# Transposing softmax weights and normalised tiles by DMA in place of TensorE, with the product with the values one step later

## The diff under test

Tiles 0 to 7 are turned by TensorE as before, with the copies out of `pT` on ScalarE and VectorE. Tiles 8 to 31 and all 33 sets of softmax weights are turned by DMA transposes, SBUF to SBUF, 256 KB each, issued by SyncE in order with its loads and stores. For tiles 8, 16 and 24 a second, smaller transpose fills the duplicate columns at the ring's end. `attend(i)` moves from the end of step i to step i+1, behind that step's first two dense groups; q and k come ahead of v in a step; one `fc` filler group moves from step 29 to the end.

```diff
-FILL = {28: 2, 29: 4, 30: 3, 31: 3, 32: 3}
+FILL = {28: 2, 29: 3, 30: 3, 31: 3, 32: 3}
...
-        now = [("v", i + 4, nh) for nh in range(2)] if i + 4 < NA else []
-        if s + 1 < NS:
-            now += [("qk", s + 1, 4 * j + h) for h in range(4)]
+        now = [("qk", s + 1, 4 * j + h) for h in range(4)] if s + 1 < NS else []
+        now += [("v", i + 4, nh) for nh in range(2)] if i + 4 < NA else []
         now += [("fc", 0, fc + k) for k in range(FILL.get(i, 0))]
...
+def turned(t):
+
+    return (t - 8) // 2 + 1
...
+        def xn_ready(s):
+            if s < 2:
+                E.wait_ge(v_xt, 4 * s + 4)
+            else:
+                E.wait_ge(d_tx[0], 16 * turned(4 * s + 2))
+                E.wait_ge(d_tx[1], 16 * turned(4 * s + 3))
+
...
-        def turn_weights(i):
-            E.wait_ge(v_pw, i + 1)
-            if i + 7 < NT:
-                E.wait_ge(v_xt, i + 8)
-            else:
-                E.wait_ge(a_pt, i)
-            for h in range(NH):
-                mm = E.transpose(pT[:, 128 * h: 128 * (h + 1)], A["pw"][:, 128 * h: 128 * (h + 1)], eye)
-            mm.then_inc(p_t, 1)
-
         def attend(i):
-            E.wait_ge(a_pt, i + 1)
+            E.wait_ge(d_tp[i % 2], 16 * (i // 2 + 1))
...
         for i in range(NA):
-            for g in BEFORE[i]:
+            for g in BEFORE[i][:2]:
                 dense(g)
-            turn_weights(i)
+            if i > 0:
+                attend(i - 1)
+            for g in BEFORE[i][2:]:
+                dense(g)
             if i + 1 in EARLY:
                 scores(i + 1)
             for g in AFTER[i]:
                 dense(g)
-            if i + 8 < NT:
-                turn_xn_tile(i + 8)
-            attend(i)
             if i + 1 < NA and i + 1 not in EARLY:
                 scores(i + 1)
-        for g in LAST:
+        dense(LAST[0])
+        attend(NA - 1)
+        for g in LAST[1:]:
             dense(g)
 
...
-        def take_weights(i):
-            E.wait_ge(p_t, turn_p(i))
-            if i >= 2:
-                E.wait_ge(p_o, i - 1)
-            w0 = 1024 * (i % 2)
-            E.activation(A["pwT"][:, w0: w0 + 1024], pT[:], AF.Copy).then_inc(a_pt, 1)
 
...
         def normalise(t):
             mv = A["mv"][:, 4 * (t % 2): 4 * (t % 2) + 4]
             E.wait_ge(a_rs, t + 1)
-            if t >= 2:
-                E.wait_ge(p_t, turn_xn(t - 2))
+            if 2 <= t < 10:
+                E.wait_ge(p_t, t - 1)
+            elif t >= 10:
+                E.wait_ge(d_tx[t % 2], 16 * turned(t - 2))
+                if t % 8 == 2:
+                    E.wait_ge(d_td, 16 * (t // 8))
...
             if i > 0:
-                E.wait_ge(p_t, turn_p(i - 1))
+                E.wait_ge(d_tp[(i - 1) % 2], 16 * ((i - 1) // 2 + 1))
...
-            if i + 8 < NT:
-                take_xn(i + 8)
...
+        def load_xn(s):
+            E.dma_start(A["xnc"][:, 4096 * (s % 2): 4096 * (s % 2) + 4096], xn_sc[s, :, :]).then_inc(d_xn[s % 2], 16)
+
+        def store_xn(s):
+            if s < 2:
+                E.wait_ge(v_xt, 4 * s + 4)
+            else:
+                E.wait_ge(d_tx[0], 16 * turned(4 * s + 2))
+                E.wait_ge(d_tx[1], 16 * turned(4 * s + 3))
+            E.dma_start(xn_sc[s, :, :].rearrange("p (k c) -> p k c", k=8),
+                        xnT[:, :, 512 * (s % 2): 512 * (s % 2) + 512]).then_inc(d_xs[s % 2], 16)
+
+        def turn_xn(t):
+
+            s, c0 = t // 4, 512 * (t // 4 % 2) + 128 * (t % 4)
+            n = dup_width(s)
+            if t % 4 == 0:
+                E.wait_ge(p_d, done_with(("v", 4 * (s - 1), 1)))
+                E.wait_ge(d_xs[s % 2], 16 * (s // 2))
+            xnb = A["xnb"][:, C * (t % 2): C * (t % 2) + C]
+            E.dma_start_transpose(xnT[:, :, c0: c0 + 128], xnb).then_inc(d_tx[t % 2], 16)
+            if t % 8 == 0:
+                E.dma_start_transpose(xnT[:, :, 1024: 1024 + n], xnb[0:n, :]).then_inc(d_td, 16)
+
+        def turn_weights(i):
+            E.wait_ge(v_pw, i + 1)
+            if i >= 2:
+                E.wait_ge(p_o, i - 1)
+            w0 = 1024 * (i % 2)
+            E.dma_start_transpose(A["pwT"][:, w0: w0 + 1024].rearrange("p (h c) -> p h c", h=NH),
+                                  A["pw"][:]).then_inc(d_tp[i % 2], 16)
+
+        for t in range(1, 10):
             if t == 5:
                 E.dma_start(A["bo"][:], bout_d).then_inc(d_bo, 16)
-            if t + 3 < NT:
+            E.wait_ge(v_xn, t + 1)
+            if t >= 8:
+                turn_xn(t)
+            load_x(t + 3)
+            if t % 4 == 0:
+                store_xn(t // 4 - 1)
+        for i in range(NA):
+            turn_weights(i)
+            t = i + 9
+            if 10 <= t < NT:
                 E.wait_ge(v_xn, t + 1)
+                turn_xn(t)
+            if 10 <= t < NT - 3:
                 load_x(t + 3)
-            if t % 4 == 0 and t > 0:
-                s = t // 4 - 1
-                E.wait_ge(v_xt, t)
-                E.dma_start(xn_sc[s, :, :].rearrange("p (k c) -> p k c", k=8),
-                            xnT[:, :, 512 * (s % 2): 512 * (s % 2) + 512]).then_inc(d_xs, 16)
-            if t >= 11:
-                store_st(t - 11)
-        E.wait_ge(v_xt, NT)
-        E.dma_start(xn_sc[NS - 1, :, :].rearrange("p (k c) -> p k c", k=8),
-                    xnT[:, :, 512: 1024]).then_inc(d_xs, 16)
-
-        def load_xn(s):
-            E.dma_start(A["xnc"][:, 4096 * (s % 2): 4096 * (s % 2) + 4096], xn_sc[s, :, :]).then_inc(d_xn[s % 2], 16)
+            if t % 4 == 0 and 10 <= t <= NT:
+                store_xn(t // 4 - 1)
+            if t == NT + 1:
+                E.wait_ge(d_xs[0], 16 * (NS // 2))
+                E.wait_ge(d_xs[1], 16 * (NS // 2))
+                load_xn(0)
+                load_xn(1)
+            if i >= 2:
+                store_st(i - 2)
 
...
```

More of the change, by code:

```diff
@@ L97, in dense_order @@
         after.append([("o", i - 2, nh) for nh in range(2)] if i >= 2 else [])
-    last = [("fc", 0, fc)] + [("o", NT - 1, nh) for nh in range(2)]
-    rest = [("fc", 0, n) for n in range(fc + 1, 32)] + [("fc", s, n) for s in range(1, NS) for n in range(32)]
+    last = [("fc", 0, fc), ("fc", 0, fc + 1)] + [("o", NT - 1, nh) for nh in range(2)]
+    rest = [("fc", 0, n) for n in range(fc + 2, 32)] + [("fc", s, n) for s in range(1, NS) for n in range(32)]
     return first, before, after, last, rest
@@ L215, in sem @@
         return stack.enter_context(nc.semaphore("s_" + name))
-    d_c, d_bo, d_wo, d_xs, d_fa, d_fb, d_cf, d_cp = (
-        sem("d_" + n) for n in ("c", "bo", "wo", "xs", "fa", "fb", "cf", "cp"))
+    d_c, d_bo, d_wo, d_td, d_fa, d_fb, d_cf, d_cp = (
+        sem("d_" + n) for n in ("c", "bo", "wo", "td", "fa", "fb", "cf", "cp"))
     d_x0 = [sem("d_x0%d" % n) for n in range(8)]
@@ L222, in build_program @@
     d_x = [sem("d_x%d" % n) for n in range(3)]
+    d_xs = [sem("d_xs%d" % n) for n in range(2)]
+    d_tx = [sem("d_tx%d" % n) for n in range(2)]
+    d_tp = [sem("d_tp%d" % n) for n in range(2)]
     d_st = [sem("d_st%d" % n) for n in range(2)]
@@ L230, in build_program @@
     p_d, p_s, p_t, p_o, p_y = (sem("p_" + n) for n in ("d", "s", "t", "o", "y"))
-    a_d, a_e, a_ln, a_rs, a_pt, a_ot, a_g = (
-        sem("a_" + n) for n in ("d", "e", "ln", "rs", "pt", "ot", "g"))
+    a_d, a_e, a_ln, a_rs, a_ot, a_g = (
+        sem("a_" + n) for n in ("d", "e", "ln", "rs", "ot", "g"))
     v_me, v_d, v_va, v_xn, v_xt, v_sm, v_cd, v_pw, v_dup, v_h, v_ac, v_ot = (
@@ L264, in dense @@
                     if kc == 0 and part == 0:
-                        E.wait_ge(v_xt, 4 * w + 4)
+                        xn_ready(w)
                     base = 3 * C * kc + 128 * part
@@ L273, in dense @@
                     if kc == 0 and part == 0:
-                        E.wait_ge(v_xt, 4 * super_of(w) + 4)
+                        xn_ready(super_of(w))
+                        if w % 8 == 0 and 8 <= w < 32:
+                            E.wait_ge(d_td, 16 * (w // 8))
                     base = 3 * C * kc + 2 * C + 512 * part
@@ L300, in turn_xn_tile @@
             E.wait_ge(v_xn, t + 1)
-            if 1 <= t < 8:
+            if t >= 1:
                 E.wait_ge(v_xt, t)
-            elif t >= 8:
-                E.wait_ge(a_pt, t - 8 + 1)
             for c in range(8):
@@ L422, in take_xn @@
         def take_xn(t):
-            E.wait_ge(p_t, turn_xn(t))
+            E.wait_ge(p_t, t + 1)
             E.activation(xnT[:, :, 128 * t: 128 * t + 128], pT[:].rearrange("p (k c) -> p k c", k=8),
@@ L467, in scalar_engine @@
                 exps(i)
+                evacuate(BEFORE[i][0])
+            else:
+                evacuate(BEFORE[i][0])
+                exps(i)
+            evacuate(BEFORE[i][1])
             if i > 0:
                 take_output(i - 1)
[L470 to L474, removed]
+            for n, g in enumerate(BEFORE[i][2:]):
+                if n == 0 and i + 10 < NT:
                     rstd(i + 10)
                 evacuate(g)
```

(20 more changed lines are left out.)

## The computation

```python
def _L0_attn_ref(x, w_qkv, w_out, b_out):          # HEADS = 8, KS = 4, ST = 2; x is (8, 4096, 1024)
    qkv = x @ w_qkv
    idx = starts[:, None] + jnp.arange(KS)[None, :]  # windows of 4 rows, one every 2 rows
    q, k, v = jnp.split(qkv[:, idx], 3, axis=-1)
    dots = jnp.einsum('bnqhd,bnkhd->bnhqk', q, k) * scale
    o = jnp.einsum('bnhqk,bnkhd->bnqhd', jax.nn.softmax(dots, axis=-1), v)
    y = o.reshape(B, N, KS, C) @ w_out + b_out
    return out.at[:, idx.reshape(-1), :].add(y.reshape(B, N * KS, C))
def _L0_ffn_ref(x, W_fc, W_proj):                  # 1024 -> 4096 -> 1024
    y = jnp.square(jax.nn.relu(x @ W_fc.T)) @ W_proj.T
    return <spike count of y over 5 steps> / 5
xn = _layernorm(x, axis=-1)
x = x + _L0_attn_ref(xn, ...) * silu(_L0_ffn_ref(xn, ...))
```

## The kernel as it stood

| | before |
|---|---|
| time, median of 3 runs | 1466.4 us |
| time of the profiled execution | 1464.88 us |
| its span, slowest core | 1463.2 us |
| spans of the 8 cores | 1461.0 to 1463.2 us |
| PE busy | 1412.4 us, 97% |
| DVE busy | 647.5 us, 44% |
| ACT busy | 393.3 us, 27% |
| chain that ended last | PE 94%, DMA 3% |
| mean DMA rate | 84 GB/s |

### One profiled run, no edit

The page is one execution under the profiler, slowest core; times in us unless marked ns, Lnnn a source line. Parts: engine busy times, 40 slices in busy tenths (PEclk is TensorE's granted clock), DMA queues, the critical chain, the costliest instruction groups (busy, mean ns, idle before and its releaser), DMA issues.

```text
span 1463.2 us, 20428 instructions; the slowest of 8 cores (1461.0 to 1463.2 us)
## 1 busy us (share of the span) xinstructions
PE 1412.4 (97%) x7274; PEld 670.2 (46%) x7274; DVE 647.5 (44%) x1168; ACT 393.3 (27%) x658; POOL 32.3 (2%) x47
## 2 busy tenths in 40 slices
PE   4699999999999999999999999999999999999997
PEld 2244545554555455444444444444444444444443
DVE  4324555455544335246246246245245245245245
ACT  3234333333333333311301311301301301311310
POOL 1000000000000010000000000000000000000000
PEclk9899999999999999999999999999999999999999
DMA  9966545534442636613013113113104104103102
GB/s 201 223 105 118 120 101 86 117 80 104 86 87 61 130 77 194 195 54 98 23 38 107 29 32 106 37 27 110 37 23 114 36 18 120 37 16 93 37 15 86
DMA packets 51137, 123.58 MB, mean 84 GB/s; under 512 B 3680, under 2 KB 18144, under 8 KB 50016
## 3 DMA queue, kind: packets, MB, share of 16 engines
q1 hardware_dynamic: 32944, 84.54, 19.4%
q0 software_dynamic: 18096, 37.75, 16.2%
HBM read 113.89 MB, written 46.14 MB: 109 GB/s over the span
## 4 chain that ended last, share of the span: by engine, by line
PE 94%; DMA 3%; another core or an unknown queue 1%; DVE 1%; issue 0%; ACT 0%; POOL 0%; DVEq 0%; ACTq 0%; POOLq 0%
PE pD L286 30%; PE pO L390 15%; PE pS L390 15%; PE pD L268 14%; PE pD L277 8%; PE pD L295 8%; DMA wq<-w_qkv 3%; PE pS L322 1%; PE pS L319 1%; PE pT L333 1%; PE pO L344 1%; PE pT L307 1%; DVE acc L656 0%; POOL wq L759 0%
## 5 line engine op out<-in xcount | busy, mean ns | idle before, releaser
L413 ACT ACTIVATE hrl<-pD 128x512 bf16<-128x512 f32 x256 | 152.8, 597 | 349.1 <-PE pD L286 341.5
L604 DVE TENSOR_TENSOR hsb<-hrl 128x512 bf16<-128x512 bf16 x256 | 108.3, 425 | 297.1 <-ACT hrl L413 296.9
L268 PE MATMUL pD<-xnT,wq 128*128 128x512 bf16 x1024 | 229.4, 382 | 5.0 <-DMA wq<-w_qkv 3.7
L286 PE MATMUL pD<-xnc,fcA 128*128 128x512 bf16 x1024 | 223.1, 379 | 0.0
L286 PE MATMUL pD<-xnc,fcB 128*128 128x512 bf16 x1024 | 222.3, 379 | 0.0
L268 PEld LDWEIGHTS pD<-xnT,wq 128*128 128x128 bf16 x1024 | 100.5, 98 | 127.4 <-issue 10.3
L286 PEld LDWEIGHTS pD<-xnc,fcB 128*128 128x128 bf16 x1024 | 100.4, 98 | 120.7
L286 PEld LDWEIGHTS pD<-xnc,fcA 128*128 128x128 bf16 x1024 | 99.8, 98 | 119.8
L277 PE MATMUL pD<-wq,xnT 128*128 128x512 bf16 x528 | 122.5, 387 | 10.4 <-DMA wq<-w_qkv 10.4
L488 ACT ACTIVATE gsb<-acc 128x1024 bf16<-128x1024 bf16 x32 | 33.8, 1055 | 336.6 <-DVE acc L656 336.6
L597 DVE SCALAR_TENSOR_TENSOR stt<-bo,pD 128x512 bf16<-128x512 f32 x60 | 41.2, 687 | 169.4 <-PE pD L295 169.4
(11 more groups left out here) (62 smaller groups left out, 869.4 us busy)
## 6 DMA issues: line engine op xcount, KB each, us to landing
xi<-x SPq DMA_DIRECT2D x32, 512.0 KB, 6.3
out<-xi SPq DMA_DIRECT2D x32, 512.0 KB, 3.9
xt<-x SPq DMA_DIRECT2D x24, 512.0 KB, 4.9
xn_sc<-xnT SPq DMA_DIRECT2D x8, 1024.0 KB, 5.1
st_sc<-stt SPq DMA_DIRECT2D x32, 256.0 KB, 2.4
wpr_sc<-w_projT POOLq DMA_DIRECT2D x16, 512.0 KB, 6.9
xnc<-xn_sc SPq DMA_DIRECT2D x8, 1024.0 KB, 9.7
sti<-st_sc SPq DMA_DIRECT2D x32, 256.0 KB, 6.6
```

Of the source, the lines that this page charges most:

```text
L268: mm = E.matmul(bank[:], A["wq"][:, base: base + 128], xnT[:, kc, c0: c0 + 512], start=(kc == 0), stop=(kc == 7))
L286: mm = E.matmul(bank[:], A["fcA" if part < 16 else "fcB"][:, w0: w0 + 128], A["xnc"][:, x0: x0 + 512], start=(kc == 0), stop=(kc == 7))
L413: E.activation(dst, pD[n % 3][:], AF.Relu if kind == "fc" else AF.Copy).then_inc(a_d, 1)
L604: E.tensor_tensor(A["hsb"][:, c0: c0 + 512], hr, hr, ALU.mult).then_inc(v_h, 1)
```

## Forecast, written ahead of the run

The prediction took TensorE to bound the kernel through attention: 1466 us before, minus 25 us of transposes removed, plus about 14 us of idle time in blocked steps, gives 1455 us, range 1434 to 1515.

## Timing with the edit

Change in run time: +4.4%.

The changed kernel takes 1531.5 us, the median of three executions (1527.1 to 1533.9 us), against 1466.0 us for the kernel before (1465.7 and 1466.4 us); executions in a slower state, in which the cores of one die show a lower granted clock, are left out here and below (one after the change took 1727.9 us, and with it the median is 1532.7 us). The ratio is 1.044, with a 95% interval of 1.0416 to 1.0466. The change costs 4.4%.

The account below looks back on a forecast made before the run.

Parts of the forecast that it names:

- TensorE sets the time: Attention stage: TensorE is 97% busy and holds 94% of the chain of waits, so what leaves it is gained.
- 57 sets of transposes: TensorE: 33 sets of weight and 24 of tile transposes removed, 0.44 us each, 25 us gained.
- an ordinary step: Steps without a blocked tile: 13 us left for one transpose, ample if it lands in 2.2 us or three times that.
- The term that was mis-sized: Every fourth step, SyncE's queue behind the ring-blocked tile: 1 to 3 us of TensorE idle, six times, first longer, about 14 us.
- a way to the slower side: Transposes land some 8 us each; blocked steps stall about 15 us, six times: about 1531 us; slower by over 2%: 0.27.

## Review

### Why the prediction was wrong

**What was right.** The forecast said that TensorE sets the time and that 57 sets of transposes at 0.44 us, 25 us in all, leave it. With the softmax weights put ahead in SyncE's queue and GpSimd's bulk loads paced, a kernel with the same DMA transposes took 1448.2 us, 1.3% less than the kernel before, run beside it (1468.3 us; ratio 0.9866, 0.985 to 0.9881). So the gain is real, and in the changed kernel waits gave it back more than three times over. The forecast also said that an ordinary step leaves room for a transpose, and 25 of 33 steps show no wait: a 256 KB transpose of weights lands in 3.9 us in the median. The Trainium skill ("Advanced Engine Details and Errata", section "X-Bar Transpose (TRN2)") says that transposing DMAs are as fast as regular ones. The trace does not bear that out here: with no other transfer about, a 256 KB transpose landed in 3.1 us and took 1.3 us of all 16 DMA engines, a 256 KB store 2.0 us and 0.7 us. For the ordinary step this did not matter.

**The main cause.** `attend`, the product of the softmax weights with v, needs weights that SyncE's one queue transposes, in order. Every fourth step they stood in it behind a tile whose transpose waits until TensorE has read the columns that it overwrites, and behind that tile's load and a 1 MB store. That made six waits, 62.8 us of idle TensorE. With the weights issued ahead of that tile with its load and store, and nothing else changed, the kernel took 1471.8 us for 1531.5 us, with 9.4 us of these waits left.

**The term that was mis-sized.** The forecast named this wait and put it at 1 to 3 us a time, 14 us in all; it measured 3.4 to 19.5 us a time, 62.8 us in all. It gave the queue 9 to 11 us from the moment the tile may go to landed weights, from the landings of a load, a 1 MB store and a 256 KB store, each taken by itself, less overlap. In one step, the one that waits until 260.2 us, it took 18 us: 4.7 us passed in issuing the five transfers ahead (two transposes held the queue for 1.2 us each), of which the forecast had priced two, the load and the 1 MB store, and 13.4 us went from the issue of the weights' transpose to its landing. The 1 MB store lands in 9.4 us beside these transposes, against 5.1 us before. So landings of transfers taken one at a time cannot be lessened for overlap when they meet in a pile: their times on the engines add up, and a transpose takes about twice that of a store of as many bytes (1.3 and 0.7 us). With only the load and the 1 MB store moved behind the weights, the five later waits came to 8.8 us for 43.3, and in two steps the delay was passed on to the next weights. How much the copies of GpSimd's queue, which also ran during these waits, add to them stays open.

**The term that was missing.** Two waits near the end of attention, 15.1 us, are of other making, which the forecast did not have: GpSimd's queue starts 6.3 MB of feed-forward weights there, and holds 92% of the DMA engines' time while a 256 KB transpose takes 16.9 us to land. Before the change the same loads ran with TensorE busy for 30.0 of 30 us beside them. With these loads paced, each piece sent only after a set of weights has landed, same bytes and nothing else changed, the kernel took 1510.8 us in a single execution, 21 us less than 1531.5 us, and both waits were gone. The Trainium skill ("DMA: Bandwidth & Descriptors", section "Issuing engines are not separate DMA queues") says that DMAs started by different engines run on the same 16 DMA engines and interleave. The 16.9 us agree.

**The price of waiting.** The forecast counted idle time alone. After each of the eight waits, of 3.4 to 19.5 us, `attend` took 1.01 us where it otherwise takes 0.61 us. In one of these steps TensorE was granted 1.2 GHz behind the wait (0.50) and 2.4 GHz (1.00) before it, and 16 matmuls took 5.62 us for 3.62. Over the eight waits that is 16.6 us, a fifth of the idle time on top of it.

Together: 25.1 us off TensorE and 7.3 us from earlier loads at the start and a smaller wait, against 77.9 us of new waits and 16.6 us of lower clock, give +62.1 us, which is the difference of the two spans. The forecast also had a way to the slower side, 1531 us, which is the measured time to half a microsecond, but by luck: it took each transpose to land late by itself, in some 8 us, and they landed in 3.9 us in the median.

### What to carry to other kernels

Work that is moved from a busy engine to a DMA queue enters that queue's order: look at what stands ahead of it, above all a transfer that waits for a semaphore, and put the transfer with the nearest deadline first. Add up what all queues move in the stretch before the deadline, the other engines' bulk loads too, and don't price a pile by landing times taken one at a time. A wait of the engine that sets the time costs more than its idle time if the clock falls with it.

### What the runs showed of the hardware

A DMA transpose of 128x1024 bf16 from SBUF to SBUF holds SyncE's queue for 1.22 us, a plain load or store mostly 0.33 to 0.56 us; when the engines were behind, one transpose held it for 11.5 us. The 60 transposes brought 61,800 packets under 512 B. With no other queue moving data such a transpose landed in 3.1 us and took 1.3 us of all 16 engines, a 256 KB store to HBM 2.0 us and 0.7 us; behind another queue's bulk loads a transpose took 16.9 us to land, and 20.6 us in another run. After each of the eight waits, of 3.4 to 19.5 us, `attend` took 1.01 us for 0.61, at a granted clock of 0.50 in the step at 260.2 us; after a wait of 1.8 us in another run it took 0.61 us.
